# A new hand-over into the third layer: keys and values together in the quantised map's first pass, outputs two groups late, first scores in its second pass

### What is the reference?

```python
x = x + tanh(g_xattn[0]) * L0_xattn(layernorm(x), ctx, ctx, ...)      # 16 heads, as layer 2
x = x + tanh(g_ffn[0])   * L0_ffn(layernorm(x), ...)                  # 16 experts
x = x + tanh(g_xattn[1]) * L1_xattn(layernorm(x), ctx, ...)           # one head
x = x + tanh(g_ffn[1])   * L1_ffn(layernorm(x), ...)                  # the quantised map
x = x + tanh(g_xattn[2]) * L2_xattn(layernorm(x), ctx, ctx, ...)      # 16 heads
x = x + tanh(g_ffn[2])   * L2_ffn(layernorm(x), ...)
x = x + tanh(g_xattn[3]) * L3_xattn(layernorm(x), ctx, ...)
x = x + tanh(g_ffn[3])   * L3_ffn(layernorm(x), ...)

def quant_act_uint8(x):                       # one scale for the whole tensor
    s = maximum(max(x), EPS) / 255.0
    return clip(round(x / s), 0, 255) * s, s
def quant_linear(x, w, b):
    xq, s_in = quant_act_uint8(x)
    wq, s_w = quant_weight_int8_perchannel(w)
    return einsum('btd,fd->btf', xq, wq) + quant_bias_int32(b, s_in, s_w)
def L1_ffn(x, w1, b1, w2, b2):                # 128 -> 512 -> 128
    return quant_linear(relu(quant_linear(x, w1, b1)), w2, b2)

def L2_xattn(query, key, value, ...):
    q, k, v = (rows @ W.T + b for each), in 16 heads of 8
    attn = softmax(q k^T / sqrt(8))
    return (attn v, heads side by side) @ Wo.T + bo
```

### Which lines change?

- The third layer's values are made in the first pass beside the keys, from the same load of the context; keys go through three buffers instead of two.
- In the second pass the outer products of a group follow two groups behind its hidden units, inside the hidden units' order. Query rows are turned at group 5; the first batch's two halves of scores stand before and after the last group's outputs. A filler of matrix products before the attention is gone.
- VectorE, not GpSimd, normalises the first two groups of the third layer. The statistics of five groups and three of the inversions move into the attention's steps 7 to 22, as does the clearing of the second value buffer (step 9).
- GpSimd clears the first parts buffer ahead of the keys, in eight pieces.
- In the first layer the first group's statistics are inverted and its rows normalised on their own, ahead of the bias rows; statistics of later groups, bias rows and the gate's norm come some steps later.

The core of the diff:

```diff
     def context_ahead(self, sp, n):
+        reach(sp, self.v_made, n - 2)
+        sp.dma_start(self.ctx_b[n % 3][:], ...).then_inc(self.ctx_in[n % 3], 16)
+    def key_buffer(self, n):
+        return (self.k_parts[0], self.k_parts[1], self.q_parts[0])[n % 3]
     def keys_scalar(self, act, n, bank):
         act.wait_ge(self.k_made, n + 1)
         reach(act, self.k_cut, n - 1)
-        reach(act, self.k_written[n % 2], 16 * (n // 2))
+        reach(act, self.k_written[n % 3], 16 * (n // 3))
...
 # Quantised.vector, first pass
-        self.rounded_bias(dve, self.b1q[:], self.w["b1"], 0, FT, self.bias_step)
         for n in range(GROUPS + 1):
             ...
+            if n == 1:
+                self.rounded_bias(dve, self.b1q[:], self.w["b1"], 0, FT, self.bias_step)
 # second pass
-        for n in range(GROUPS + 2):
-            hq(n); ys(n - 1); self.after.row_stats(dve, n - 2)
+        for n in range(GROUPS):
+            hq(n)
+            if n == GROUPS - 1:
+                heads.row_maxima(dve, 0, 0)
+            if n > 0:
+                self.scaled_rows(dve, n - 1)
+            if n in (1, 4, 6):
+                self.stats(dve, {1: 0, 4: 1, 6: 2}[n])
+            if n == 2:
+                heads.normalise(dve, 0)
+            if n == 5:
+                heads.queries_rest(dve, 0)
+        heads.row_maxima(dve, 0, 1)
+        self.scaled_rows(dve, GROUPS - 1)
+        heads.normalise(dve, 1)
...
 # Quantised.scalar
+        raised(0)
+        raised(1)
+        for n in range(GROUPS):
+            heads.keys_scalar(act, n, self.bank(6))
+            heads.values_scalar(act, n, self.bank(7))
+            if n + 2 < GROUPS:
+                raised(n + 2)
...
-            if n + 1 < GROUPS:
-                heads.values_scalar(act, n + 1, self.bank(6))
+            if n == 4:
+                heads.take_rows(act, 0)
             if n == 5:
-                heads.scalar(act, 1)
+                heads.take_queries(act, 0)
...
 # Quantised.tensor, first pass
             if n + 1 < GROUPS:
-                heads.keys_tensor(pe, n + 1, self.bank(6 + (n + 1) % 2))
-        heads.values_tensor(pe, 0, self.bank(6))
+                heads.keys_tensor(pe, n + 1, self.bank(6))
+                heads.values_tensor(pe, n + 1, self.bank(7))
 # second pass
-            if n + 1 < GROUPS:
-                heads.values_tensor(pe, n + 1, self.bank(6))
-            if n == GROUPS:
-                pe.wait_ge(self.u_ready, self.UNITS)
-                keep_busy(pe, self.bank(2), g["ident"], self.w["w1"], 3)
-            if n > 0:
-                outputs(n - 1)
-            if n == 5:
-                heads.tensor(pe, 1)
+                if f == 1:
+                    if n == 5:
+                        heads.turn_rows(pe, 0)
+                    if n > 1:
+                        outputs(n - 2)
+            if n == 5:
+                heads.queries(pe, 0)
+        outputs(GROUPS - 2)
+        pe.wait_ge(self.u_ready, self.UNITS)
+        heads.scores(pe, 0, 0)
+        outputs(GROUPS - 1)
+        heads.scores(pe, 0, 1)
...
 # Quantised.gpsimd
-            if n == 1:
+            if n == 0:
                 self.after.invert(pool, 0, 1)
-                self.heads.normalise(pool, 0)
             if n == 3:
-                self.after.invert(pool, 1, 2)
-                self.heads.normalise(pool, 1)
+                self.heads.cut_q(pool, 0)
             if n == 5:
-                self.after.invert(pool, 2, 4)
+                self.after.invert(pool, 1, 3)
             if n == 6:
-                self.heads.gpsimd(pool, 2)
+                self.heads.gpsimd(pool, self.heads.NEG_LAG)
...
 # later_layers, gpsimd
-                norm.invert(pool, 4, 6)
-                a.gpsimd(pool, 7)
-                a.gpsimd(pool, 6)
-                norm.invert(pool, 6, 8)
-                pool.wait_ge(m1.again, m1.UNITS)
-                a.clear_values(pool, 1)
                 for s in range(8, a.STEPS):
                     a.gpsimd(pool, s)
+                    if s == 8:
+                        a.cut_q(pool, 1)
+                    if s == 9:
+                        pool.wait_ge(m1.again, m1.UNITS)
+                        a.clear_values(pool, 1)
+                    if s in NORM_AGAIN_AT:
+                        norm.invert(pool, *NORM_AGAIN_AT[s])
 # tensor
-                keep_busy(pe, bank(2), g["ident"], w["w2"], 2)
-                for s in range(6, a.STEPS):
-                    a.tensor(pe, s, 5 if s == 6 else None)
+                for s in range(7, a.STEPS):
+                    a.tensor(pe, s, 5 if s == 8 else None)
...
+STATS_AGAIN_AT = {7: 3, 8: 4, 13: 5, 15: 6, 19: 7}
+NORM_AGAIN_AT = {10: (3, 5), 18: (5, 7), 22: (7, 8)}
...
 # opening, gpsimd
+                norm_a.invert(pool, 0, 1)
+                pool.wait_ge(a0.xn_ready, 1)
                 a0.gpsimd(pool, 1)
-                norm_a.invert(pool, 0, 2)
+                norm_a.invert(pool, 1, 2)
 # opening, vector
+                a0.normalise(dve, 0)
                 bias_cuts()
-                a0.normalise(dve, 0)
```

More of the change, by code:

```diff
@@ L174, in __init__ @@
         if self.ahead:
-            self.k_written, self.v_kept = [sem(f"k_written{i}") for i in range(2)], sem("v_kept")
+            self.k_written, self.v_kept = [sem(f"k_written{i}") for i in range(3)], sem("v_kept")
         self.parts_clear = [sem(f"parts_clear{i}") for i in range(3)]
@@ L210, in normalise, with clear_parts, clear_parts_scalar @@
             last.then_inc(self.xn_ready, 1)
[L212 to L218, removed]
+    def clear_parts(self, pool, i, pieces=1):
+        n = 2 * self.PAIRS // pieces
+        flat = self.parts_t[i][:].rearrange("p s (c r) t -> p (s c) (r t)", r=min(n, self.PAIRS)).bitcast(F32)
+        if pieces == 1:
+            pool.memset(self.parts_t[i][:].bitcast(F32), 0.0).then_inc(self.parts_clear[i], 1)
+            return
+        for c in range(pieces):
+            last = pool.memset(flat[:, c], 0.0)
+        last.then_inc(self.parts_clear[i], 1)
+    def clear_parts_scalar(self, act, i, side=None):
+        part = self.parts_t[i][:] if side is None else self.parts_t[i][:, side:side + 1]
+        flat = part.rearrange("p s r t -> p (s r t)").bitcast(F32)
+        last = act.activation(flat, self.g["ident"][:, 0:1].to_broadcast([128, (2 if side is None else 1) * self.PAIRS * GT // 2]),
+                              ACT.Copy, scale=0.0)
+        if side != 0:
+            last.then_inc(self.parts_clear[i], 1)
     def clear_values(self, eng, i):
         pairs = self.v_aug[i][:].rearrange("t b (p a) e -> t (b p) (a e)", a=2)
-        eng.memset(self.v_aug[i][:], 0.0).then_inc(self.v_clear, 1)
+        if self.ahead:
+            for j in range(GB):
+                last = eng.memset(self.v_aug[i][:, j], 0.0)
+        else:
+            last = eng.memset(self.v_aug[i][:], 0.0)
+        last.then_inc(self.v_clear, 1)
         eng.wait_ge(self.v_clear, 3 * i + 1)
@@ L280, in values_scalar, with turn_rows, take_rows @@
         act.activation(self.kept_values[n], bank, ACT.Copy).then_inc(self.v_kept, 1)
+    def turn_rows(self, pe, n):
+        pe.wait_ge(self.xn_ready, n + 1)
+        if self.ahead:
+            reach(pe, self.q_rest, n)
+        else:
+            pe.wait_ge(self.k_rest, n + 1)
+        for j in range(GB):
+            last = pe.transpose(self.ps_a[:, j], self.xn[n % 2][:, j], self.g["ident"])
+        last.then_inc(self.xt_made, 1)
+    def take_rows(self, act, n):
+        act.wait_ge(self.xt_made, n + 1)
+        reach(act, self.q_made, n)
+        act.activation(self.xn_t[:], self.flat_a, ACT.Copy).then_inc(self.xn_taken, 1)
@@ new lines, in queries, with take_queries @@
+    def queries(self, pe, n):
+        pe.wait_ge(self.xn_taken, n + 1)
+        pe.matmul(self.flat_a, self.w["wq_t"], self.xn_t[:], start=True, stop=True).then_inc(self.q_made, 1)
+    def take_queries(self, act, n):
+        act.wait_ge(self.q_made, n + 1)
+        self.parts_sent(act, n - 2)
+        if self.ahead and n == 0:
+            act.wait_ge(self.k_written[2], 16 * 2)
+        act.activation(self.q_parts[n % 2][:, 0], self.flat_a, ACT.Identity, bias=self.w["bq"]).then_inc(self.q_high, 1)
@@ new lines, in queries_rest, with scores @@
+    def queries_rest(self, dve, n):
+        dve.wait_ge(self.q_high, n + 1)
+        reach(dve, self.q_cut, n)
+        if self.ahead and n == 0:
+            dve.wait_ge(self.k_cut, GROUPS)
+        dve.scalar_tensor_tensor(self.q_left[:], self.flat_a, self.w["bq"], self.q_parts[n % 2][:, 0],
+                                 ALU.add, ALU.subtract).then_inc(self.q_rest, 1)
+    def scores(self, pe, n, half):
+        gn, j4 = n // GB, n % GB
+        pt = self.parts_t[gn % 3]
+        if half == 0:
+            pe.wait_ge(self.part_in[gn % 3], self.READS * (gn // 3 + 1))
+        reach(pe, self.max_ready, 2 * n + half)
+        for j in range(4):
+            for a in range(2):
+                lo, p = 64 * a, 4 * half + j
```

(83 more changed lines are left out.)

139 lines of the change are left out of this document (64 added, 75 removed).

### What did one profiled run look like?

One profiled execution on the slowest core, in us unless ns is written; L12 is line 12 of the kernel. 1 busy time (PEld: TensorE's weight loads), 2 busy tenths in 40 slices (PEclk: granted clock), 3 DMA queues, 4 the chain that ended last, 5 costly groups with the idle time before them and its releaser, 6 DMA issues.

```text
span 824.4 us, 20874 instructions
## 1 busy us (share of the span) xinstructions
PE 717.0 (87%) x7976; PEld 492.4 (60%) x7976; DVE 562.0 (68%) x1423; ACT 409.7 (50%) x748; POOL 413.4 (50%) x907
## 2 busy tenths in 40 slices
PE   5699899998999999999699666866999999688884
PEld 2366677775666666666488423533666666476763
DVE  3777777865677766765368677664888887457673
ACT  3367677764222222222366346835777776445551
POOL 7677565763103101011464386687555646558863
PEclk9699999999999999999999768995999999989998
DMA  4745333204443234441011035222423320001111
GB/s 136 190 146 184 119 92 99 60 3 103 106 102 86 61 65 105 103 102 29 26 40 52 0 96 179 84 73 81 118 80 102 95 67 3 14 14 52 36 31 39
DMA packets 68546, 65.37 MB, mean 79 GB/s; under 512 B 4752, under 2 KB 58720, under 8 KB 68192
## 3 DMA queue, kind: packets, MB, share of 16 engines
q1 hardware_dynamic: 67728, 60.09, 27.6%
q10 hardware_dynamic: 720, 3.95, 1.4%
HBM read 39.64 MB, written 5.51 MB: 55 GB/s over the span
## 4 chain that ended last, share of the span: by engine, by line
PE 24%; POOL 10%; DVE 10%; ACT 4%; issue 2%; DMA 1%; DVEq 0%; POOLq 0%; ACTq 0%
PE later_ps L500 3%; PE later_ps L486 2%; POOL n_rough L90 2%; DVE n_stats L72 2%; PE later_ps L472 2%; PE later_ps L490 1%; ACT a_probs L408 1%; PE later_ps L524 1%; DVE a_rowmax L364 1%; POOL a_xn L207 1%; PE later_ps L570 1%; POOL x L1781 1%; ACT a_parts_t L1271 1%; PE later_ps L2007 1%; PE later_ps L1935 1%
## 5 line engine op out<-in xcount | busy, mean ns | idle before, releaser
L88 POOL TENSOR_SCALAR n_eps_var<-n_mv 128x4 f32<-128x4 f32 (+1 forms) x31 | 11.5, 370 | 197.9 <-DVE n_mv L79 183.5
L734 ACT ACTIVATE m_silu<-ps_s 128x512 f32<-128x512 f32 x64 | 38.2, 597 | 117.5 <-PE ps_e L772 116.0
L364 DVE TENSOR_REDUCE a_rowmax<-later_ps 128x8 f32<-128x1024 f32 x64 | 78.2, 1222 | 23.1 <-PE later_ps L472 22.0
L364 DVE TENSOR_REDUCE a_rowmax<-ps_s 128x8 f32<-128x1024 f32 x64 | 78.1, 1220 | 20.7 <-PE ps_s L472 19.7
L408 ACT ACTIVATE a_probs<-later_ps 128x1024 f32<-128x1024 f32 x64 | 65.6, 1025 | 29.7 <-PE later_ps L490 27.9
L695 DVE TENSOR_TENSOR m_prod<-m_silu,ps_e 128x512 f32<-128x512 f32 x64 | 43.8, 684 | 52.4 <-ACT m_silu L734 52.4
L408 ACT ACTIVATE a_probs<-ps_e 128x1024 f32<-128x1024 f32 x64 | 65.5, 1024 | 26.7 <-PE ps_e L490 23.4
L771 PE MATMUL ps_s<-m_xs,wp 128*128 128x512 f32 x128 | 67.2, 607 | 0.0
L772 PE MATMUL ps_e<-m_xs,wp 128*128 128x512 f32 x128 | 66.3, 600 | 0.0
L337 POOL TENSOR_TENSOR a_negmax<-a_zeros,a_rowmax 128x16 bf16<-128x16 f32 x64 | 14.2, 222 | 82.7 <-DVE a_rowmax L364 82.5
L700 DVE TENSOR_TENSOR m_hid<-m_prod,a_parts_t 128x512 f32<-128x512 f32 x64 | 44.3, 692 | 7.0
(11 more groups left out here) (396 smaller groups left out, 1939.5 us busy)
## 6 DMA issues: line engine op xcount, KB each, us to landing
a_parts_t<-a_q_parts SPq DMA_DIRECT2D x96, 128.0 KB, 2.5
a_parts_t<-combine SPq DMA_DIRECT2D x16, 768.0 KB, 9.8
a_ctx_b<-ctx_t SPq DMA_DIRECT2D x24, 256.0 KB, 3.5
a_parts_t<-a_k_parts SPq DMA_DIRECT2D x48, 128.0 KB, 2.5
a_parts_t<-key_parts SPq DMA_DIRECT2D x48, 128.0 KB, 2.9
a_parts_t<-combine SPq DMA_DIRECT2D x16, 256.0 KB, 3.8
a_cs<-ctx_t SPq DMA_DIRECT2D x16, 256.0 KB, 2.6
key_parts<-a_k_parts SPq DMA_DIRECT2D x8, 384.0 KB, 2.7
```

Source lines behind the costliest of these rows:

```text
L364: dve.tensor_reduce(self.rowmax[n % self.BUFS][:, :, 4 * half:4 * half + 4], self.ps_s, AX.X, ALU.max).then_inc(self.max_ready, 1)
```

### How fast was the old version?

| | |
|---|---|
| time, median of 3 runs | 821.79 us (821.28 to 823.9) |
| the profiled execution: time, span | 826.4 us, 824.4 us |
| mean granted TensorE clock | 0.942 |
| busy: TensorE, VectorE, ScalarE, GpSimd | 717.0, 562.0, 409.7, 413.4 us |

### Did it help?

Faster: a run takes 2.9% less time than it did.

The changed kernel took 798.62 us (798.13 to 802.28) against 822.01 us (821.28 to 823.9) of the kernel before: a ratio of 0.971, 95% interval 0.9683 to 0.9737, or 23.4 us less. The forecast was 804 us, range 796 to 814. On another occasion the same two kernels took 800.86 and 823.38 us, ratio 0.9717 (0.9676 to 0.9757).

A forecast was written before the change was run, and what follows sets the result against it. No engine was taken as full: key cuts and stores paced the first pass, hand-overs and GpSimd's queue the second. 10 + 7 + 6 - 4, less some 2, plus about 1, gave 18 us saved: 804 us, range 796 to 814.

The forecast's parts named there:

- The forecast's way to the other side: TensorE stays at half clock, first pass grows 9 us, second stays 36 us, inverses delay attention: 829 us; slower 0.06.
- Second pass and hand-over: Map's second pass takes 26 us instead of 36, and the 6 us between pass and third layer's first scores vanish.
- the bound in the forecast: In the map's second pass, ScalarE's rectifications, 22.7 us, limit how short the estimated 26 us can get.
- First pass: Map's first pass, given the values' work, takes 33 to 38 us instead of 35: 0 to 4 us lost.
- the addition of TensorE's work: In the first pass, values 9.5, keys 10.9 and map products 12.7 us add to some 33 us of TensorE work.
- the wait for the store of the keys: In the first pass, a third key buffer takes this wait away; no separate size given.
- The clock: In the first pass, a fuller TensorE should be granted more clock than the earlier 0.74; no separate gain given.
- The first layer's opening: In the first layer, earlier normalisation gains about 1 us.
- First scores to first values: In the third layer's attention, this stretch takes 11 us instead of 18.3; 7 us in the sum.
- What is paid back: Statistics and inverses moved inside the attention steps cost some 2 us.

### Why was the prediction right, and where its parts were wrong?

The forecast of 804 us (faster) met 798.62 us. The direction and the place were right; of the terms two were far too small, two too large, and the errors partly cancelled, so that the total came this near is in part luck. The forecast's way to the other side ended at 829 us; its own terms, 9 us lost and about 1 won, give 830.

**The main cause.** The largest single part of the gain, 11.6 of the 28.0 us that the traces differ by, is in the second pass of the map, where GpSimd's in-order queue stood between the query rows and the third layer's first scores. In the kernel before, the chain of work that ended last stays on GpSimd from 522.7 to 550.8 us, but for two stays of 1.3 us with VectorE's statistics: inversions, two groups of rows normalised, additions to x, and only then the cut of the first query parts (start, us, what):

```profile
528.54 3.13 POOL a_xn L207 x4
...
537.78 4.19 POOL a_xn L207 x4
...
549.59 1.16 POOL a_q_parts L327
```

With the inversions, the normalisations and the late cut of the queries put back on GpSimd in that pass, the kernel took 814.27 us beside 800.86 us of the changed one, 13.4 us more, and the stretch from the second maximum to the first scores, 43.2 us in the kernel before and 31.6 us in the changed one, went back to 45.3 us. That is more than the 11.6 us which the stretch had gained: in that kernel TensorE also waited 6.6 us for the first rows in the midst of the pass, where the kernel before waited 1.5 us. So it is shown that this queue can take the whole gain of the stretch, but not that 13.4 us is its share. Normalising alone on GpSimd cost only about 2 us of the stretch; it is the whole backlog ahead of one short cut that counts.

**Second pass and hand-over: 16 us forecast (36 to 26 us, and 6 us more to the scores), 11.6 us measured.** The forecast put most of it into the pass, by taking the values' work out. But first to last hidden unit went only from 29.1 to 27.0 us, of which ScalarE, the bound in the forecast, rectified for 22.2 us. The gain lay between the last hidden unit and the first scores, 13.8 us before and 4.4 us after. The 36 us were the length of a window with round ends, and its last 7.6 us already belonged to the hand-over; the 26 us fit the hidden units, but the hand-over did not vanish. The two groups of lag had no price in the forecast: inside the hidden units they are needed, since with one group there the kernel took 811.11 us, 10.3 us more, in a ring of waits TensorE to ScalarE to VectorE (TensorE waited 12.6 us for VectorE's rounding, VectorE 12.8 us for ScalarE, ScalarE 11.4 us for TensorE).

**First pass: 0 to 4 us lost forecast, 9.0 us gained (37.3 to 28.3 us).** The step that failed is the addition of TensorE's work at the durations of the kernel before: 9.5 + 10.9 + 12.7 = 33 us, as if TensorE set the pass at a half-granted clock. It was idle for more than a third of that pass (23.11 us busy of 37.30). What set most of it was the wait for the store of the keys with two buffers, which the forecast named but gave no price: in the kernel before, the chain that ended last spends 4.55 and 2.64 us in this store, and ScalarE waited for it three times, 8.1 us together, the longest time here:

```profile
489.32 0.69 ACT L261 ACTIVATE a_q_left<-later_ps,wp 128x512 f32<-128x512 f32 x1 [4.38 <-DMA key_parts<-a_k_parts]
```

Of the 9.0 us, 7.2 were gained behind the start of the second group's cut, where these waits lie, and 1.8 ahead of it. With two key buffers alone put back, the changed kernel's pass was 4.1 us longer; so the store's share is 4 to 7 us, and the rest was not taken apart.

GpSimd's clear of 3.8 us between the cuts of the first two groups is another matter. Put back alone it made the pass 3.7 us longer, and together with two key buffers 8.2 us (36.5 us, and 806.67 us in all, 5.8 more than the changed kernel). But in the kernel before it held nothing: it was over 0.36 us before the second group's keys came from TensorE and ScalarE, the cut waiting for ScalarE (GpSimd's timeline):

```profile
477.36 3.79 POOL L213 MEMSET a_parts_t<- 128x4096 f32 x1
481.50 1.16 POOL L267 TENSOR_TENSOR a_q_left<-a_q_left,a_k_parts 128x512 f32<-128x512 f32 x1 [0.36 <-ACT a_k_parts L262]
```

There these keys came late for other reasons: their product stood behind the first hidden products, which waited for VectorE's rounding of a bias, and the granted clock was 0.50 from the first maximum to that cut (0.78 in the changed kernel). Once the keys came earlier, the clear had to move as well. In the changed kernel VectorE's maxima are most of the pass (17.3 of 28.3 us, VectorE busy 25.36), and the added products fit beside them.

**The clock.** The forecast expected a fuller TensorE to be granted more clock, and the strongest way against it was that this would fail. It did not: the granted clock in the pass was 0.73 before, with TensorE busy 23.11 of 37.30 us, and 0.92 with the values added, busy 23.19 of 28.30; 1.2 and 2.4 GHz are its two levels, and the key products fell from 873 to 651 ns on average. The Trainium skill, "TensorE: Matmul & The Clock Gate", Part 1, says that "the default state is throttled, and activity releases the throttle"; the trace agrees, by that 0.73 and 0.92. But the clock alone did not make the pass short: with both waits put back it stood at 0.86 and the pass took 36.5 us, and with two buffers alone it was 0.96 with the pass 4.1 us longer than in the changed kernel. In the second pass it went the other way, which the forecast passed over: from the second maximum to the first scores the clock fell from 0.93 to 0.80, with TensorE busy 34.69 of 43.20 us before and 23.99 of 31.60 after. What that costs no run shows.

**The first layer's opening: about 1 us forecast, 2 to 5 measured.** With the old opening put back the ratio to the kernel before was 0.9781 instead of 0.9717, 5.3 us, with intervals that overlap; two traces of the changed kernel give 5.3 and 2.3 us. The forecast saw the earlier normalisation only. It passed over VectorE's order at the next step, where statistics, bias rows and the gate's norm stood between the maxima of the first and second batch and TensorE waited up to 4.8 us for them (4.3 with the old opening put back); in the changed kernel the longest such wait is 1.5 us.

**First scores to first values: 18.3 to 11 us forecast, 16.8 measured.** The clock there is 0.59 (0.52 before), and in these steps VectorE also scales and normalises rows between the maxima: in the changed kernel TensorE waits 2.9 us for a maximum that stands behind a normalisation of 2.0 us. The forecast gave these steps 11 us without a term for that work.

**What is paid back: 2 us forecast for the statistics and inversions moved into the attention, 3.1 measured** (first product with the values to last scores, 119.9 us before and 123.0 after; VectorE 96.85 and 101.13 us busy, GpSimd 65.78 and 77.92). One more small gain was not in the sum: the turn of the first maximum no longer stands behind a key product of about 2 us on TensorE.

The three parts taken out one by one, 13.4 (GpSimd's queue), 5.8 (the key buffers and the clear) and 5.3 us (the opening), make 24.5 us where the whole is 22.5 to 23.4 us. That the sums are near does not show that nothing else counts: the first is more than its stretch had gained, the second holds a clear that cost the kernel before nothing, and one group of lag instead of two cost 10.3 us in that same stretch, so the parts overlap. What the move of the values alone is worth was not tried, since it would need the context loaded a second time as before.

### What carries over to other kernels?

Before a stage is priced by the busy time of its largest engine, look at what ended its idle time: here the first pass lost 4 to 7 us to a store without a spare buffer, not to TensorE. A wait that is taken away can uncover the next: a clear that had held nothing would have cost 3.7 us in the changed kernel, had it not moved too. In an in-order queue, put the short operation that the next stage waits for (here a cut of 1.7 us) ahead of all work that can be done later, and move that later work to steps where the engine has idle time. When products of one group go in between the next group's, count the engines in the ring: here it had three hand-overs, and one group of lag instead of two cost 10 us.

### What did the runs show of the hardware?

VectorE's row normalisation was slower where GpSimd worked beside it. In the changed kernel's timeline of VectorE four instructions of one form took:

```profile
12.46 1.11 DVE L208 TENSOR_SCALAR a_xn<-x,na_mv,na_rstd 128x128 f32<-128x128 f32 x4 [1.53 <-POOL na_rstd L98]
...
18.11 3.97 DVE L208 TENSOR_SCALAR a_xn<-x,na_mv,na_rstd 128x128 f32<-128x128 f32 x4 [0.49 <-POOL na_rstd L98]
```

During the first GpSimd had nothing to do; during the second it made a cast, a subtraction and a clear without a pause. On GpSimd four such normalisations took 3.13 and 4.19 us in the kernel before, and 3.14 and 5.09 us in the changed kernel with that work put back on GpSimd. The Trainium skill, "SBUF — State Buffer", section "Who interferes with whom", says that VectorE in its two-port modes, which `tensor_scalar` can enter, and GpSimd hold a shared pair of ports in turn, one blocking the other for a whole instruction; the 1.11 and 3.97 us agree with it, but no trace here shows in which mode these instructions ran, and no run set the ports apart from other causes.
